# One transformer layer on one core: a ring of twelve exponential tiles, and new orders at the borders of its stages

### What does this kernel compute?

```python
x = x + attn(cond(x, cond_weight, ids_a), wq, wk, wv, wo)      # cond: one of 8 matrices for each sequence
x = x + ffn(lora(x, ids_b, W, b, lora_A, lora_B), gate, up, down)

# attn: 32 heads of 16, 8 key heads, rotary positions; 128 tokens, so the masks leave the causal one
scores = q @ k.T / 4, where key <= query
out = softmax(scores) @ v @ wo.T
# lora: x @ W.T + b + 2 * (x @ A[id]) @ B[id]
# ffn: h = silu(g) * u, where g, u and the down projection are 4-bit integers times a scale, plus a low-rank part
```

### What was edited?

- The exponentials go round a ring of twelve tiles, the eight of `slots` and four more in memory that is free at that time, and wait for the sums of twelve blocks earlier.
- `normalise` stands ahead of the selects of a sequence, and the low part of the attention's output (`attention_lo`) ahead of its seventh select.
- `values` and `sums` of the odd part (`c` = 1) of the sequence before stand behind the first pair of scores, no longer behind the second; at the end of a half the sums come ahead of the values.
- `w2` is loaded and split earlier: its load stands right behind the small LoRA loads, its high parts ahead of the last sequence's output, and two of its four low parts too.
- The output projection finishes its banks one by one in its last two steps, and so does the last step of the second linear layer; the LoRA product stands one step earlier.
- The conversions of the down stage are waited for with `D_CHUNKS - 1` counts for each half, which is how often `s_dn` is raised; one conversion stands ahead of the last `hidden`.

```diff
 EVACUATE_AT = 4
-NORMALISE_AT = 1
-SPLIT_AT = 2
+SPLIT_AT = 3
+LOW_AT = 6
+RING = 12
...
+        def exps(i, s):
+            n = s % RING
+            if n < 8:
+                return slots[:, n, :]
+            return (more1 if i else more0)[:, n - 8, :]
...
             elif m >= I_TILES + 2:
-                eng.wait_ge(s_dn, i * D_CHUNKS + m - I_TILES - 1)
+                eng.wait_ge(s_dn, i * (D_CHUNKS - 1) + m - I_TILES - 1)
...
                 def load_w2():
-                    sp.wait_ge(s_ST, (i + 1) * 8 * NB)
+                    sp.wait_ge(s_cond, (i + 1) * KB)
                     sp.dma_start(stage_flat[:, 0:2048], c2_w).then_inc(s_w2raw, 16)
 
                 load_shift(0)
                 load_lora()
+                load_w2()
                 if i:
                     for b in range(1, NB):
                         load_shift(b)
-                    load_w2()
                 else:
...
                         if r == 0:
                             for b in range(1, NB):
                                 load_shift(b)
-                            load_w2()
...
-                        act.wait_ge(s_ST, i * 32 + 8 * b + n + 1)
-                        if b:
-                            act.wait_ge(s_pused, i * 8 + 2 * b - (1 if n < 4 else 0))
-                        nc.scalar.activation(slots[:, n, :], bank[ST_BANK[(8 * b + n) % 3]][:, :], ACT.Exp,
+                        s = 8 * b + n
+                        act.wait_ge(s_ST, i * 32 + s + 1)
+                        if s >= RING:
+                            act.wait_ge(s_pused, i * 8 + (s - RING) // 4 + 1)
+                        nc.scalar.activation(exps(i, s), bank[ST_BANK[(8 * b + n) % 3]][:, :], ACT.Exp,
                                              scale=QK_SCALE).then_inc(s_exp, 1)
                 attention_hi(NB - 2)
+                act.wait_ge(s_w2raw, i * 16 + 16)
+                act.wait_ge(s_ST, (i + 1) * 8 * NB)
+                for k in range(KB):
+                    nc.scalar.activation(w2[:, 0, k, :], raw_w2[:, k, :], ACT.Copy).then_inc(s_w2hi, 1)
...
-                act.wait_ge(s_w2raw, i * 16 + 16)
-                for k in range(KB):
-                    nc.scalar.activation(w2[:, 0, k, :], raw_w2[:, k, :], ACT.Copy).then_inc(s_w2hi, 1)
...
-                        if b > 1 and n == NORMALISE_AT:
+                        if b > 1 and n == 0:
                             normalise(b - 2)
-                        if b > 1 and n == SPLIT_AT + 1:
+                        if b > 1 and n == LOW_AT:
                             attention_lo(b - 2)
...
                 normalise(NB - 2)
                 attention_lo(NB - 2)
+                w2_lo(0)
+                w2_lo(1)
                 b = NB - 1
                 for j in range(GROUPS):
                     pool.wait_ge(s_ahi, i * ON + b + j + 1)
                     nc.gpsimd.tensor_tensor(att[:, 1, j, S * b:S * b + S], nrm[:, b % 2, S * j:S * j + S],
                                             f(att[:, 0, j, S * b:S * b + S]), ALU.subtract).then_inc(s_alo, 1)
-                for k in range(KB):
-                    pool.wait_ge(s_w2hi, i * KB + k + 1)
-                    nc.gpsimd.tensor_tensor(w2[:, 1, k, :], raw_w2[:, k, :], f(w2[:, 0, k, :]),
-                                            ALU.subtract).then_inc(s_w2lo, 1)
+                w2_lo(2)
+                w2_lo(3)
...
+                convert(I_TILES + 2)
                 hidden(I_TILES - 1)
-                for m in range(I_TILES + 2, LATE + I_TILES + 1):
+                for m in range(I_TILES + 3, W_CHUNKS - 1):
                     convert(m)
                 low_rank(2, 0, bank[0])
-                for m in range(LATE + I_TILES + 1, W_CHUNKS):
-                    convert(m)
+                convert(W_CHUNKS - 1)
...
                 for b in range(NB):
                     pair(b, 0)
                     issue_next(2)
-                    pair(b, 1)
                     issue_next(2)
                     if b:
                         values(b - 1, 1)
                         sums(b - 1, 1)
                     issue_next(1)
+                    pair(b, 1)
+                    issue_next(2)
                     pair(b, 2)
                     issue_next(2)
                     pair(b, 3)
-                    issue_next(2)
                     values(b, 0)
                     sums(b, 0)
+                sums(NB - 1, 1)
                 values(NB - 1, 1)
-                sums(NB - 1, 1)
...
-                for j in range(GROUPS):
+                for j in range(2):
                     pe.wait_ge(s_alo, i * ON + NB + j)
                     for o in range(KB):
+                        project_out(j, o)
+                for o in range(KB):
+                    for j in range(2, GROUPS):
+                        pe.wait_ge(s_alo, i * ON + NB + j)
+                        last = project_out(j, o)
+                    last.then_inc(s_wo, 1)
```

More of the change, by code:

```diff
@@ L62, in adaln_attn_ffn @@
         bank = [ctx.enter_context(nc.psum_tensor(f"bank{k}", [P, T], F32)) for k in range(8)]
+        with nc.sbuf_tensor("more1", [P, 4, T], F32) as more1:
+            pass
         projw = sb("projw", [P, 2, KB, PROJ * P], F32R)
@@ L67, in adaln_attn_ffn @@
         guA = sb("guA", [P, 2, KB, 4, R], F32R)
+        with nc.sbuf_tensor("more0", [P, 4, T], F32) as more0:
+            pass
         guB = sb("guB", [P, 2, IP], F32R)
@@ L618, in _ @@
                     for n in range(NKV):
-                        if b > 1 and n == NORMALISE_AT:
+                        if b > 1 and n == 0:
                             normalise(b - 2)
-                        if b > 1 and n == SPLIT_AT + 1:
+                        if b > 1 and n == LOW_AT:
                             attention_lo(b - 2)
                         pool.wait_ge(s_exp, i * 32 + 8 * b + n + 1)
-                        p = slots[:, n, :].rearrange("p (j q) -> p j q", j=GROUPS)
+                        p = exps(i, 8 * b + n).rearrange("p (j q) -> p j q", j=GROUPS)
                         nc.gpsimd.affine_select(out=p, in_=p, compare_op=ALU.is_ge, fill=0.0, base=0,
@@ L628, in _, with w2_lo @@
                                                 channel_multiplier=-1).then_inc(s_p, 1)
+                def w2_lo(k):
+                    pool.wait_ge(s_w2hi, i * KB + k + 1)
+                    nc.gpsimd.tensor_tensor(w2[:, 1, k, :], raw_w2[:, k, :], f(w2[:, 0, k, :]),
+                                            ALU.subtract).then_inc(s_w2lo, 1)
                 normalise(NB - 2)
                 attention_lo(NB - 2)
+                w2_lo(0)
+                w2_lo(1)
                 b = NB - 1
@@ L778, in _ @@
                     reciprocal(b, j)
+                    if j == 0:
+                        dve.wait_ge(s_vals, i * 8 + 2 * b + 2)
                     dve.wait_ge(s_rec, i * 16 + 4 * b + j + 1)
@@ L996, in values @@
                         last = mm(bank[0][32 * m:32 * m + 32, :], vpad[:, b, 2 * m + c, :],
-                                  slots[:, ST_ORDER.index(2 * m + c), :],
+                                  exps(i, 8 * b + ST_ORDER.index(2 * m + c)),
                                   start=(c == 0), stop=(c == 1), tile_position=(0, 32 * m))
@@ L1004, in sums @@
                         pe.wait_ge(s_rec, i * 16 + 4 * b)
+                    pe.wait_ge(s_p, i * 32 + 8 * b + 4 * c + 4)
                     for m in range(PAIRS):
-                        last = mm(bank[1][32 * m:32 * m + 32, :], ones2[:, c, :], slots[:, ST_ORDER.index(2 * m + c), :],
+                        last = mm(bank[1][32 * m:32 * m + 32, :], ones2[:, c, :],
+                                  exps(i, 8 * b + ST_ORDER.index(2 * m + c)),
                                   start=(c == 0), stop=(c == 1), tile_position=(0, 32 * m))
@@ L1067, in _, with project_out, second @@
                     pe.wait_ge(s_wolo, 1)
-                for j in range(GROUPS):
+                def project_out(j, o):
+                    return split3(bank[4 + o][:, :], wow[:, 0, j, P * o:P * o + P], wow[:, 1, j, P * o:P * o + P],
+                                  att[:, 0, j, :], att[:, 1, j, :], j == 0, j == GROUPS - 1)
+                for j in range(2):
                     pe.wait_ge(s_alo, i * ON + NB + j)
                     for o in range(KB):
[L1071 to L1074, removed]
+                        project_out(j, o)
[4 more added lines that the diff above has]
+                    last.then_inc(s_wo, 1)
+                def second(k, o):
+                    split3(bank[o][:, :], w2[:, 0, k, P * o:P * o + P], w2[:, 1, k, P * o:P * o + P],
+                           x1[:, 0, k, :], x1[:, 1, k, :], k == 0, False)
                 for k in range(KB):
@@ L1078, in _ @@
                     pe.wait_ge(s_x1lo, i * KB + k + 1)
-                    if k == KB - 1:
+                    if k == 2:
+                        pe.wait_ge(s_x1, i * KB + KB)
                         pe.wait_ge(s_la, (i + 1) * 16 * NB)
```

(10 more changed lines are left out.)

### Where does the old version spend its time?

How to read it: one execution, slowest core, us unless ns; L and a number is a source line. 1 busy time by engine, 2 the same in 40 slices (tenths; PEclk the granted TensorE clock), 3 DMA queues, 4 the chain that set the end, 5 groups by cost and what they waited for, 6 DMA issues and landing times.

```text
span 402.6 us, 5121 instructions
## 1 busy us (share of the span) xinstructions
PE 370.1 (92%) x1856; PEld 260.0 (65%) x1856; DVE 235.7 (59%) x361; ACT 157.5 (39%) x274; POOL 155.4 (39%) x154
## 2 busy tenths in 40 slices
PE   6999987889989999999999997988899999999893
PEld 2988432223777888887899853422287788888682
DVE  0068685844635579995422777583531548999315
ACT  1256144442633267673002322445331326676200
POOL 6035953566760013324033372457765001424200
PEclk9899989988989999999999998896999999999999
DMA  7953731003213634345084272000502043433002
GB/s 224 409 184 129 264 88 69 3 1 106 87 55 126 241 104 147 115 131 211 0 240 180 78 285 70 15 2 3 209 22 84 0 156 118 145 112 124 0 0 105
DMA packets 21130, 46.72 MB, mean 116 GB/s; under 512 B 2674, under 2 KB 8690, under 8 KB 19826
## 3 DMA queue, kind: packets, MB, share of 16 engines
q1 hardware_dynamic: 18514, 45.28, 32.0%
q10 hardware_dynamic: 2592, 1.13, 1.1%
HBM read 36.31 MB, written 2.10 MB: 95 GB/s over the span
## 4 chain that ended last, share of the span: by engine, by line
PE 72%; DVE 9%; DMA 5%; POOL 5%; issue 3%; ACT 2%; SPq 2%; ACTq 1%; DVEq 0%; POOLq 0%
PE bank L1118 10%; PE bank L1117 10%; PE bank L879 6%; PE bank L880 5%; PE bank L881 5%; PE bank L1147 4%; PE bank L1148 4%; PE bank L1006 4%; PE bank L910 4%; DVE nrm L736 3%; PE bank L996 3%; DMA bias<-in_c_b_dram 3%; PE bank L1122 2%; PE bank L886 2%; PE bank L956 2%
## 5 line engine op out<-in xcount | busy, mean ns | idle before, releaser
L1117 PE MATMUL bank<-arena,wf 128*128 128x512 f32 x176 | 68.5, 389 | 0.0
L1118 PE MATMUL bank<-arena,wf 128*128 128x512 f32 x176 | 68.5, 389 | 0.0
L626 POOL TENSOR_SCALAR_AFFINE_SELECT slots<-slots 128x512 f32<-128x512 f32 x64 | 38.8, 635 | 41.2 <-ACT slots L488 41.1
L488 ACT ACTIVATE slots<-bank 128x512 f32<-128x512 f32 x64 | 33.7, 603 | 47.1 <-PE bank L983 47.0
L716 DVE TENSOR_REDUCE mx<-bank 128x4 f32<-128x512 f32 x64 | 41.0, 682 | 17.2 <-PE bank L960 16.6
L517 ACT ACTIVATE wf<-stage 128x512 fp32r<-128x512 int32 x32 | 20.1, 634 | 57.7 <-PE bank L1122 40.4
L646 POOL TENSOR_TENSOR xc<-slots,xc 128x512 fp32r<-128x512 f32 x8 | 11.0, 1375 | 78.7 <-ACT xc L534 78.7
L736 DVE RECIPROCAL nrm<-bank 128x128 f32<-128x128 f32 x32 | 28.1, 916 | 21.5 <-PE bank L1006 21.5
L1118 PEld LDWEIGHTS bank<-arena,wf 128*128 128x128 f32 x176 | 33.0, 188 | 6.9
L1117 PEld LDWEIGHTS bank<-arena,wf 128*128 128x128 f32 x176 | 33.0, 188 | 6.9
L836 DVE SCALAR_TENSOR_TENSOR slots<-slots 128x512 f32<-128x512 f32 x22 | 32.7, 1485 | 0.8
(11 more groups left out here) (137 smaller groups left out, 774.2 us busy)
## 6 DMA issues: line engine op xcount, KB each, us to landing
stage<-in_gu_q_dram SPq DMA_DIRECT2D x22, 512.0 KB, 3.8
stage<-in_dn_q_dram SPq DMA_DIRECT2D x10, 512.0 KB, 3.2
raw<-in_cond_w_dram SPq DMA_DIRECT2D x4, 1024.0 KB, 8.4
arena<-arena SPq DMA_DIRECT2D x16, 256.0 KB, 2.5
stage<-in_cond_w_dram SPq DMA_DIRECT2D x3, 1024.0 KB, 7.6
arena<-slots SPq DMA_DIRECT2D x8, 256.0 KB, 2.4
stage<-in_c_w_dram SPq DMA_DIRECT2D x2, 1024.0 KB, 4.8
out_dram<-slots SPq DMA_DIRECT2D x8, 256.0 KB, 4.9
```

Source lines behind the costliest of these rows:

```text
L488: nc.scalar.activation(slots[:, n, :], bank[ST_BANK[(8 * b + n) % 3]][:, :], ACT.Exp, scale=QK_SCALE).then_inc(s_exp, 1)
L626: nc.gpsimd.affine_select(out=p, in_=p, compare_op=ALU.is_ge, fill=0.0, base=0, pattern=[[0, GROUPS], [1, S]], channel_multiplier=-1).then ...
L1117: mm(ps[w][:, :], wt[:, w, k, :], xb[:, 0, k, :], start=(k == 0), stop=False)
L1118: mm(ps[w][:, :], wt[:, w, k, :], xb[:, 1, k, :], start=False, stop=(k == KB - 1))
```

### How long did it take before?

| | before |
|---|---|
| median of three runs | 404.1 us (403.96 to 406.53) |
| profiled execution, its own time | 405.43 us |
| its span | 402.6 us |
| granted TensorE clock, mean | 0.961 |
| PE busy | 370.1 us (92%) |
| DVE busy | 235.7 us (59%) |
| ACT busy | 157.5 us (39%) |
| POOL busy | 155.4 us (39%) |
| chain that ended last, PE's share | 72% |

### What was predicted before the run?

TensorE was taken as the bound, so the change was worth what it did to its short gaps: 9.2 us off, 5 us on, net about 4 us off, a little less with clock losses: 400.5 us, between 396 and 405.5.

### Faster or slower?

Change in run time: +1.2%.

The changed kernel took 410.65 us (median of 20 runs, 404.78 to 415.56) and the kernel before 403.28 us (median of 20 runs, 400.67 to 408.98). The ratio is 1.0124, with a 95% interval of 1.0096 to 1.0152, so the change costs about 5 us by the ratio; the medians lie 7.4 us apart. The ratio leaves out executions over 1.5% longer than the fastest of their kernel, ten of the changed kernel's 20 and its profiled one (413.85 us, 412.1 us of span) among them, so stage times read from that trace are some us above those of a median run.

The account below looks back on a forecast made before the run.

Parts of the forecast that it names:

- 5 us of added ones: Costs set against the gains: w2 parts on GpSimd, 0.4 and 1.5 us, and w2's load, about 3 us.
- The other outcome that the forecast named: w2's load holds shift rows 5 us, TensorE returns at half clock: 407 us; slower by over 1% had chance 0.16.
- The removed waits: Waits gone at the second linear layer and in the down stage: 7.2 us of the 9.2 us off.
- The gap ahead of the second linear layer: TensorE's wait for x1's low part, plus half-clock matmuls in the first half, goes: 3.5 us, second half 0.9 us.
- The corrected count: Second half's down stage: a chunk converted one chunk earlier, 1.7 us off, and 0.6 us at the last chunk.
- The last chunk: End of the second half's down stage: 0.6 us off by the corrected semaphore count.
- The odd sums and normalise: Attention: placing both earlier gives about 0.5 us in each of four batches, 2 us off.
- the ring that was said to give nothing: Attention's exponentials: no gain from the ring, since they wait for scores, not for their slots.
- The load: w2's 1 MB ahead of the second batch's shift rows, where TensorE already waits: about 3 us added, perhaps lower clock.
- w2's parts on GpSimd: Two parts ahead of the last batch's low parts delay the output projection: 0.4 us first half, 1.5 us second.
- The conversion: Down stage of the first half: about 0.5 us off.
- The clock: Whole kernel: net gain of about 4 us made a little less by clock losses.

### Why was the prediction wrong?

The forecast was 400.5 us, by 9.2 us of removed waits against 5 us of added ones. Measured, the change made the kernel 1.24% slower (1.0096 to 1.0152), with a median of 410.65 us, beyond the forecast's range of 396 to 405.5. The other outcome that the forecast named, 407 us by waits for shift rows and ahead of the projection at half clock, was nearer; it had two of the four causes, and a chance of 0.16 for all that is slower by over 1%.

**The main cause.** Four of the new orders put work ahead of what TensorE waits for: the load of `w2` ahead of the second sequence's shift rows, the odd values and sums ahead of the second pair of scores, two parts of `w2` on GpSimd ahead of the last sequence's low parts, and one conversion ahead of the last hidden tile. With these four undone and the rest of the change kept, the kernel took 393.27 us, a ratio of 0.9774 to the kernel before, where the whole change has 1.0124: the four orders cost 3.5%, some 14 us, and hide a gain of 9 us. With the first two undone alone it was 0.9956, so they are about half of the cost. The cost of each order singly comes from stages of traces, not from ratios.

**The removed waits, forecast 7.2 us without the odd sums and normalise: partly right.** The gap ahead of the second linear layer went, and the stretch from the projection to gate and up is 2.6 us shorter in the first half and 1.4 us in the second (forecast 3.5 and 0.9). The corrected count was to take 1.7 us from one chunk of the second down stage and 0.6 us from the last. The first wait stayed (1.71 us before, 1.58 after), because the conversion that it is for is now ready on VectorE but not on ScalarE; with that conversion put back behind the last hidden tile it was 0.49 us. The last chunk gave more than was said: VectorE's last conversion no longer holds back the sums behind it, and the stretch from the second low-rank product to the end fell from 13.3 to 11.0 us. The gain of 9 us with the four orders undone is near the 9.2 us by luck: in those traces the attention alone is 8.7 us shorter than before, where the forecast had 2 us.

**The odd sums and normalise, forecast 2 us of gain: the step that failed by its sign.** Both were counted as earlier, and so as better, by 0.5 us in each of four sequences, for which no row stood. But TensorE's values and sums were what covered ScalarE's exponentials of the second pair. With them ahead of that pair ScalarE stood idle 3.39 us in the third sequence, and TensorE then waited for it three times. With the load undone, putting the old order of the pairs back as well took the attention stages from 117.2 to 109.2 us. In the four traces with the new order the third sequence takes 9.9 to 11.9 us, in the three with the old order put back 9.2 us each time. What the forecast had right may be the rest: with the old order and the new place of normalise and the ring, the third sequence takes 9.2 us where it took 10.1 and 9.8 us before. Ring and normalise, and the sums ahead of the values at the end of a half, were not tried apart, so which of them gives this, the ring that was said to give nothing included, stays open.

**The load, forecast 3 us: the right mechanism, less than half its size.** It was worked out for the wait in the first half alone; the second half had no wait for shift rows before. The rows of the second half queue behind the 1 MB just as well: 3.89 us of wait, and 2.15 us in the first half. Behind either wait the values run at half clock, 1.94 us for what takes 1.06 us. With the load put behind the shift rows the stretch from the first sequence to the third fell by 7.4 us over both halves. The wait itself differs between executions: with the load early it is 2.15 to 3.45 us in the first halves of four traces, and 3.89, 3.57, 1.58 and 0 us in the second; with the load behind the shift rows it is 0 to 2.26 us in four first halves, where loads of 704 and 256 KB stand ahead of the rows all the same, and 0 in the second. But the stretch, over both halves, is 46.0 to 49.2 us in all four with the load early and 39.9 to 41.8 us in all four with it late.

**w2's parts on GpSimd, forecast 1.9 us.** The waits were 1.81 and 1.94 us. From the last sequence's first scores to the projection the changed kernel takes 15.4 and 15.7 us; with the load and the pairs undone it is 14.6 and 14.5 us, and with w2's split (and the conversion) undone too 12.2 us in both halves, so the split's place costs about 2.3 us in each. Undone alone, it did not show as clearly: the stretch became 0.2 us longer in the first half, where the values ran at half clock, and 1.6 us shorter in the second. Undoing it gives back 2 us in the first half, where the old gap of the second linear layer returns.

**The conversion, forecast 0.5 us of gain in the first half: a cost.** A chunk needs the halves of two engines, which the forecast did not tell apart; VectorE's half came earlier, ScalarE's, which ends the wait, stood behind the last hidden tile. TensorE waited 1.88 us where it had waited 0.48 us, with seven matmuls 0.43 us apart behind it; with the old order and the corrected count the down stages reach their low-rank part 3.8 us sooner than in the changed kernel, summed over the halves, of which 1.6 us are the lower clock behind the first wait. The last step of VectorE's last hidden tile also became slower: 1.67 us beside a subtraction of GpSimd, 0.69 us with the old order, where it started first. The Trainium skill, page "SBUF — State Buffer", section "SBUF: two separate sides", says that a VectorE instruction with two inputs in SBUF and a GpSimd instruction that reads SBUF hold a shared pair of ports one after the other. The trace agrees: VectorE's instruction started at 187.54 us, GpSimd's ended at 188.66 us, and VectorE's ended 0.55 us behind that.

**The clock, forecast as "a little less".** The mean granted clock of the profiled executions was 0.961 before, 0.951 with the change, 0.974 with two orders undone and 0.987 with all four; the medians over all executions on record are 0.956 with the change (20 of them), 0.972 with two undone and 0.976 with four, and 0.965 in the kernel before beside the last two. In the trace of the changed kernel the waits of 2.15, 3.89, 1.81 and 1.88 us cost their own length and then a stretch of matmuls at 1.2 GHz; behind those of 1.94 us ahead of the second projection and 1.58 us in the second down stage the granted clock was 1.00. This is part of how costs of 1 to 4 us in a place came to 14 us. The Trainium skill, page "TensorE: Matmul & The Clock Gate", section "HAM oscillation — how this bites in real kernels", describes groups of matmuls that come back from a wait for DMA at half clock and so pay twice. Behind the waits of 2.15 and 3.89 us for shift rows the trace agrees; behind one of 2.26 us, with the load and the pairs undone, it does not, as the values took 1.06 us there.

### What carries over to other kernels?

"Earlier" is a move along one engine's fixed order, so for each instruction that moves up, look at what it moves down, on its own engine and its queue: here shift rows behind 1 MB, a pair of scores behind values and sums, a low part behind two others. Where two engines each make half of a tile, read when the slower half comes, even if the profile names the other. And when several such moves go in together, undo them together as well as singly: alone, at four runs each, none of the four showed in the ratio, while all of them were worth 3.5%.

### What did the runs show of the hardware that was not expected?

Equal waits did not have equal clocks behind them. In the second attention stage the mean granted clock was 0.92 in the changed kernel; with all four orders undone it was 1.00, though single waits of up to 1.25 us stand there too. In the third sequence of the first half, behind the three waits of about 0.5 us for ScalarE, the values took 1.93 us in the changed kernel and 1.06 us in the kernel with w2's split undone, which has the same order and the same three waits. In the first down stage the 6.5 us behind a wait of 1.88 us had a granted clock of 0.74 in the changed kernel, and those behind a wait of 1.87 us one of 1.00 with w2's split undone, which leaves that stage as it is. What decides it is not shown.

The clock and the time go together from execution to execution. With four orders undone, three of six executions had a granted clock of 0.987 and took 389.2 to 392.1 us, and three had 0.954 to 0.965 and took 394.4 to 397.6 us. A lower clock can also hide a wait: with only the conversion put back, TensorE came to the second half's shift rows at a granted clock of 0.65, from their issue on, and did not wait for them, where the changed kernel came at 1.00 and waited 3.89 us. What a trace shows of the clock is that of one execution.
